# Convolution and state-space stages of an early-fusion model: coefficients as weights, and rows handed over through memory

### Which function is being tuned?

```python
dA = (1.0 + dtA / 2) / (1.0 - dtA / 2)
Ct = B[None] * C / (1.0 - dtA / 2) * dt[:, None]
V = jnp.exp(jnp.log(dA)[:, :, None] * l)               # 256 channels, 64 states, l = 0..511
K = 2.0 * jnp.einsum('chn,hnl->chl', Ct, V).real       # c = 16 sequences: the image rows
txt = relu(relu(x_txt[..., None] @ w1 + b1) @ w2 + b2) @ w3 + b3     # the text rows
h = jnp.concatenate([K, txt], axis=1)                  # (16, 384, 512)
h = h + ssd(layernorm(h))                              # 32 heads, chunks of 64 rows, out_w and out_b at its end
```

### What was edited?

In the convolution stage the coefficient products Wa become the weights (64 columns) and V1 and V2 are streamed (128 columns). Even channels of a group go to output partitions 0 to 63, odd ones to 64 to 127. ScalarE copies the group into a double-buffered tile, and eight transfers a group write it as rows to a new array h0 in memory. The last text projection moves here too, and stores its rows to h0. The state-space stage loads its tiles from h0, three deep, without transposes and copies. GpSimd's addition of the output bias to h now waits for the normalised rows of the same tile.

```diff
 # tok_phase, tensor
-                for h in range(HG):
-                    o = psK[u][:, h * 64:h * 64 + 64]
-                    r = wa[:, u, h].rearrange("p l c -> p (l c)")
-                    pe.matmul(o, v1[:, u, h, :], r, start=True, stop=False)
-                    last = pe.matmul(o, v2[:, u, h, :], r, start=False, stop=True)
+                for q in range(HG // 2):
+                    for v, begin in ((v1, True), (v2, False)):
+                        for two in range(2):
+                            h = 2 * q + two
+                            last = pe.matmul(psK[u][64 * two:64 * two + 64, L0 * q:L0 * q + L0],
+                                             wa[:, u, h].rearrange("p l c -> p (l c)"), v[:, u, h, :],
+                                             start=begin, stop=not begin)
 # tok_phase, scalar
-                act.activation(hT[:, :, :, bass.ds(g * HG, HG)],
-                               psK[u][:, :].rearrange("p (h l c) -> p c l h", h=HG, l=L1), ACT.Copy)\
-                   .then_inc(k_copied, 1)
+                if lap is not None:
+                    act.wait_ge(stored[u], 16 * 2 * L1 * lap)
+                act.activation(kept[:, u].rearrange("p q n -> p (q n)"), psK[u][:, :], ACT.Copy).then_inc(k_copied, 1)
 # tok_phase, sync
+            txt.store(sp)
+            def step(g, u):
+                sp.wait_ge(k_copied, g + 1)
+                group = rows[:, bass.ds(g * HG, HG), :].rearrange("c (q two) (l n) -> two l c q n", two=2, l=L1)
+                for two in range(2):
+                    for l in range(L1):
+                        at = 64 * two + 16 * l
+                        sp.dma_start(group[two, l], kept[at:at + 16, u]).then_inc(stored[u], 16)
 # TextStates, tensor (scalar copies each to a tile, sync stores it)
+        for b in range(B):
+            if b >= 2:
+                pe.wait_ge(self.rows_copied, b - 1)
+            pe.matmul(self.psR[b % 2][:, :], self.h2[:, TXT * b:TXT * b + TXT], self.w3b[:, :], start=True, stop=True)\
+              .then_inc(self.rows_in_psum, 1)
 # ssd_phase, sync
             def load(s, d):
-                k, b = s.slot(d, 3), s.lap(d, 3)
-                if k < 2:
-                    sp.dma_start(hTt[:, k], hT[:, bass.ds(b, 1), :, k * P:k * P + P].rearrange("p a l t -> p (a l) t"))\
-                      .then_inc(tile_loaded[k], 16)
-                else:
-                    sp.dma_start(txs[:, :], h2T[:, bass.ds(b * P, P)]).then_inc(tile_loaded[2], 16)
+                sp.dma_start(h[:, s.slot(d, 3), :], hin_v[:, bass.ds(s.t(d), 1), :].rearrange("p a n -> p (a n)"))\
+                  .then_inc(h_loaded[s.slot(d, 3)], 16)
 # ssd_phase, gpsimd, head
-                pool.tensor_tensor(hb[:, s.slot(d, 6), :], h[:, s.slot(d, 2), :], orow[:, :], ALU.add).then_inc(hb_ready, 1)
+                pool.wait_ge(xn_ready, s.t(d + 1))
+                pool.tensor_tensor(hb[:, s.slot(d, 6), :], h[:, s.slot(d, 3), :], orow[:, :], ALU.add).then_inc(hb_ready, 1)
 # ssd_phase, vector, stats
-                dve.wait_ge(h_copied, s.t(d + 1))
+                dve.wait_ge(h_loaded[s.slot(d, 3)], 16 * (s.lap(d, 3) + 1))
 # ssd_phase, scalar: h_copy is gone; tensor: h_rows is gone
-                if s.live(2):
-                    h_rows(s, 2)
 # ssd_phase, tensor, before the transposes of Y
-                    if s.live(2):
-                        pe.wait_ge(h_copied, s.t(3))
+                    pe.wait_ge(proj_copied, s.t() + 1 if s.live(0) else s.t())
+                    if s.live(0):
+                        pe.wait_ge(dA_ready, s.t(1))
```

More of the change, by code:

```diff
@@ L94, with __init__ @@
 class TextStates:
-    def __init__(self, nc, mem, ctx, h2T, w1, b1, w2, b2, pos):
+    def __init__(self, nc, mem, ctx, w1, b1, w2, b2, pos, w3b, rows):
         sem = lambda name: mem.sem("txt_" + name)
         sb = lambda name, shape, dt=F32: ctx.enter_context(nc.sbuf_tensor("txt_" + name, shape, dt))
-        self.h2T, self.sources, self.n = h2T, (w1, b1, w2, b2, pos), B * TXT
-        self.p, self.h1 = sb("pos", [P, self.n], I32), sb("h1T", [P, self.n])
+        self.sources, self.rows, self.n = (w1, b1, w2, b2, pos, w3b), rows, B * TXT
+        self.p, self.h1, self.h2 = sb("pos", [P, self.n], I32), sb("h1T", [P, self.n]), sb("h2T", [65, self.n])
         self.cols = sb("cols", [P, 2])
-        self.b2c, self.w2 = sb("b2", [64, 1]), sb("w2", [P, 64])
+        self.b2c, self.w2, self.w3b = sb("b2", [64, 1]), sb("w2", [P, 64]), sb("w3_b3", [65, D])
+        self.out = sb("rows", [P, 2, D])
         self.ps = ctx.enter_context(nc.psum_tensor("txt_ps", [64, self.n], F32))
-        self.loaded, self.h1_ready, self.h2_ready, self.ones_set = (
-            sem("loaded"), sem("h1_ready"), sem("h2_ready"), sem("ones_set"))
+        self.psR = [ctx.enter_context(nc.psum_tensor(f"txt_psR{i}", [P, D], F32)) for i in range(2)]
+        self.loaded, self.h1_ready, self.h2_in_psum, self.h2_ready, self.ones_set, self.rows_in_psum, self.rows_copied = [
+            sem(n) for n in ("loaded", "h1_ready", "h2_in_psum", "h2_ready", "ones_set", "rows_in_psum", "rows_copied")]
+        self.stored = [sem(f"stored{i}") for i in range(2)]
     def sync(self, sp):
-        w1, b1, w2, b2, pos = self.sources
+        w1, b1, w2, b2, pos, w3b = self.sources
         sp.dma_start(self.p[:, :], row(pos)).then_inc(self.loaded, 16)
@@ L115, in sync, with store @@
         sp.dma_start(self.w2[:, :], w2).then_inc(self.loaded, 16)
+        sp.dma_start(self.w3b[:, :], w3b).then_inc(self.loaded, 16)
+    def store(self, sp):
+        for b in range(B):
+            sp.wait_ge(self.rows_copied, b + 1)
+            sp.dma_start(self.rows[b, TOK:SEQ, :], self.out[:, b % 2, :]).then_inc(self.stored[b % 2], 16)
     def gpsimd(self, pool):
-        pool.memset(self.h2T[64:65, :], 1.0).then_inc(self.ones_set, 1)
-        pool.wait_ge(self.ones_set, 1)
+        pool.memset(self.h2[64:65, :], 1.0).then_inc(self.ones_set, 1)
     def scalar(self, act):
-        act.wait_ge(self.loaded, 80)
+        act.wait_ge(self.loaded, 96)
         act.activation(self.h1[:, :], self.p[:, :], ACT.Relu, bias=self.cols[:, 1:2], scale=self.cols[:, 0:1])\
            .then_inc(self.h1_ready, 1)
-        act.wait_ge(self.h2_ready, 1)
-        act.activation(self.h2T[0:64, :], self.ps[:, :], ACT.Relu, bias=self.b2c[:, :])
+        act.wait_ge(self.h2_in_psum, 1)
+        act.activation(self.h2[0:64, :], self.ps[:, :], ACT.Relu, bias=self.b2c[:, :]).then_inc(self.h2_ready, 1)
+        for b in range(B):
+            act.wait_ge(self.rows_in_psum, b + 1)
+            if b >= 2:
+                act.wait_ge(self.stored[b % 2], 16 * (b // 2))
+            act.activation(self.out[:, b % 2, :], self.psR[b % 2][:, :], ACT.Copy).then_inc(self.rows_copied, 1)
     def tensor(self, pe):
@@ L132, in tensor, with tok_phase @@
                              start=True, stop=True)
-        last.then_inc(self.h2_ready, 1)
-def tok_phase(nc, mem, hT, c_ri, c_ir, log_dt, inv_a_real, a_imag, b_re, b_im, sign, text):
+        last.then_inc(self.h2_in_psum, 1)
+        pe.wait_ge(self.h2_ready, 1)
+        pe.wait_ge(self.ones_set, 1)
+        for b in range(B):
+            if b >= 2:
+                pe.wait_ge(self.rows_copied, b - 1)
+            pe.matmul(self.psR[b % 2][:, :], self.h2[:, TXT * b:TXT * b + TXT], self.w3b[:, :], start=True, stop=True)\
+              .then_inc(self.rows_in_psum, 1)
+def tok_phase(nc, mem, h_out, c_ri, c_ir, log_dt, inv_a_real, a_imag, b_re, b_im, sign, text):
     sem = lambda name: mem.sem("tok_" + name)
@@ L149, in tok_phase @@
         pr, pi = sb("G_re", [P, TOK, L1]), sb("G_im", [P, TOK, L1])
-        flat = [hT[:, 2 * i:2 * i + 2].rearrange("p c l h -> p (c l h)") for i in range(4)]
-        first = hT[:, 8].rearrange("p l h -> p (l h)")
+        products, first = sb("products", [P, 4, 8 * TOK]), sb("dA", [P, 2 * TOK])
+        flat = [products[:, i, :] for i in range(4)]
+        kept = sb("K", [P, 2, HG // 2, L0])
         ex = sb("exps", [P, 2, TOK])
@@ L158, in tok_phase @@
             sem(n) for n in ("loaded", "exp_done", "factors_ready", "K_ready", "K_copied", "C_loaded", "W_products")]
-        txt = TextStates(nc, mem, ctx, *text)
+        stored = [sem(f"stored{i}") for i in range(2)]
+        rows = h_out.rearrange("(c r) n -> c r n", r=SEQ)
+        txt = TextStates(nc, mem, ctx, *text, rows)
         block = ctx.enter_context(nc.Block())
@@ L176, in _ @@
             sp.dma_start(x2[:, :, :], c_ir).then_inc(c_loaded, 16)
+            txt.store(sp)
[6 more added lines that the diff above has]
+                        sp.dma_start(group[two, l], kept[at:at + 16, u]).then_inc(stored[u], 16)
+            with sp.Fori(0, GROUPS // 2) as i:
+                for u in range(2):
+                    step(2 * i + u, u)
+            for u in range(2):
+                sp.wait_ge(stored[u], 16 * 2 * L1 * (GROUPS // 2))
+                sp.wait_ge(txt.stored[u], 16 * (B // 2))
         @block.scalar
```

(74 more changed lines are left out.)

### Where does the old version spend its time?

One profiled execution on the slowest core, in us unless ns is written; L12 is line 12 of the kernel. 1 busy time (PEld: TensorE's weight loads), 2 busy tenths in 40 slices (PEclk: granted clock), 3 DMA queues, 4 the chain that ended last, 5 costly groups with the idle time before them and its releaser, 6 DMA issues. The chain is left out here.

```text
span 3762.1 us, 67324 instructions
## 1 busy us (share of the span) xinstructions
PE 3177.4 (84%) x23439; PEld 1978.6 (53%) x23440; DVE 2257.3 (60%) x4288; ACT 1358.5 (36%) x2527; POOL 1400.5 (37%) x1501
## 2 busy tenths in 40 slices
PE   1997999999899945999999399999999457379899
PEld 0995555555555522444444166666666457234444
DVE  8664555565556568999997466666665655612122
ACT  0002433444344443777777233333332621011111
POOL 0003444454444404666665011111111011756565
PEclk6556999999999967999999699999999555689999
DMA  1001000000000040111110211111110456245455
GB/s 63 0 0 37 22 21 19 27 19 27 19 21 24 21 158 28 43 42 39 42 42 28 104 38 52 52 49 52 51 35 28 134 180 223 105 156 195 165 197 171
DMA packets 125838, 256.55 MB, mean 68 GB/s; under 512 B 21915, under 2 KB 42027, under 8 KB 122479
## 3 DMA queue, kind: packets, MB, share of 16 engines
q1 hardware_dynamic: 99960, 170.44, 13.2%
q0 software_dynamic: 25664, 82.99, 6.7%
HBM read 147.86 MB, written 100.27 MB: 66 GB/s over the span
## 5 line engine op out<-in xcount | busy, mean ns | idle before, releaser
L2611 PE MATMUL exp_ps<-expert_weights,exp_xT 128*128 x880 | 399.4, 597 | 1.6 <-ACT exp_xT L2563 1.6
L1075 POOL TENSOR_TENSOR ffn_val<-ffn_val,ffn_gate 128x512 f32<-128x512 f32 x192 | 244.1, 1271 | 193.9 <-DVE ffn_val L1190 167.4
L2585 DVE SCALAR_TENSOR_TENSOR exp_result<-exp_ps,gates_of_places,exp_row_pair 128x512 f32<-128x512 f32 x110 | 82.6, 751 | 348.7 <-PE exp_ps L2611 348.7
L780 PEld LDWEIGHTS ssd_ps<-ssd_x_dt,ssd_mixing_matrix 64*64 64x64 f32 x6144 | 205.1, 136 | 164.9 <-issue 164.7
L453 POOL TENSOR_TENSOR ssd_dA_steps<-ssd_dA,ssd_causal 128x2048 f32<-128x2048 f32 x48 | 187.7, 3911 | 258.4 <-DVE ssd_dA L591 258.4
L1767 PE MATMUL att_ps<-att_x_parts,att_qkv_ternary 128*128 128x384 bf16 x1536 | 271.3, 327 | 2.8 <-DVE att_x_parts L1629 2.5
L2611 PEld LDWEIGHTS exp_ps<-expert_weights,exp_xT 128*128 128x128 f32 x880 | 159.6, 191 | 161.3 <-issue 161.3
L2563 ACT ACTIVATE exp_xT<-exp_ps 128x512 f32<-128x512 f32 x110 | 65.7, 597 | 481.4 <-PE exp_ps L2601 481.4
L780 PE MATMUL ssd_ps<-ssd_x_dt,ssd_mixing_matrix 64*64 64x16 f32 x6144 | 232.9, 209 | 0.0
L771 PE MATMUL ssd_ps<-ssd_out_wT,ssd_YT 128*128 128x512 f32 x384 | 217.7, 651 | 9.0 <-DVE ssd_mixing_matrix L619 8.3
L209 PE MATMUL tok_ps<-tok_Wa,tok_V 128*128 128x64 f32 x512 | 162.4, 421 | 68.7 <-DVE tok_Wa L315 68.7
(11 more groups left out here) (398 smaller groups left out, 6909.1 us busy)
## 6 DMA issues: line engine op xcount, KB each, us to landing
h<-ssd_result SPq DMA_DIRECT2D x48, 256.0 KB, 2.1
ffn_h<-h SPq DMA_DIRECT2D x48, 256.0 KB, 2.6
h<-ffn_result SPq DMA_DIRECT2D x48, 256.0 KB, 2.0
att_h<-h SPq DMA_DIRECT2D x16, 768.0 KB, 6.2
att_h_again<-h SPq DMA_DIRECT2D x16, 768.0 KB, 5.0
first_rows<-att_result SPq DMA_DIRECT2D x48, 256.0 KB, 2.1
rt_h<-first_rows SPq DMA_DIRECT2D x48, 256.0 KB, 3.9
first_rows<-rt_xn SPq DMA_DIRECT2D x48, 256.0 KB, 2.0
```

The costliest lines, as they stand in the source:

```text
L780: last = pe.matmul(PY[r, HD * hh:HD * hh + HD], M[r, hh, :], xdt[r, p, HD * hh:HD * hh + HD], start=True, stop=True)
L1075: tt(vp[:, s.slot(0, 2), c], vp[:, s.slot(0, 2), c], gp[:, c], ALU.mult).then_inc(product_ready, 1)
L2611: last = pe.matmul(Y[s.slot()][:, :], xT[:, s.slot(0, 2), k, :], wall[:, k, bass.ds(e, 1), :].rearrange("p a n -> p (a n)"), start=(k == 0 ...
```

### What were the times without the change?

| what | value |
|---|---|
| median of 3 runs | 3753.71 us |
| the profiled execution's own time | 3763.82 us |
| its span | 3762.1 us |
| mean granted TensorE clock | 0.871 of full speed |
| TensorE busy over the span | 3177.4 us (84%) |
| VectorE busy | 2257.3 us (60%) |
| ScalarE busy | 1358.5 us (36%) |
| GpSimd busy | 1400.5 us (37%) |
| convolution stage, main loop | about 88 to 307 us |
| state-space stage | about 307 to 1357 us |

### What was expected?

TensorE was taken to set the pace in the convolution stage and to be the limit in the state-space stage. The terms were 3754 - 80 + 3 + 82 + 87 = 3846 us, predicted as 3845 us, range 3720 to 3905.

### Did it help?

Slower: a run takes 2.8% more time than it did.

| | before | after |
|---|---|---|
| median | 3758.32 us (4 runs, 3753.62 to 3764.51) | 3868.52 us (4 runs, 3854.46 to 3870.05) |
| ratio | | 1.0284, 95% interval 1.0253 to 1.0315 |
| span of the profiled execution | 3762.1 us | 3852.7 us |
| start of the state-space stage | 308.4 us | 233.8 us |
| its last result | 1358.0 us | 1446.2 us |

The kernel became 110 us slower by the medians and 90.6 us slower by the two profiled executions (the profiled one after is the fastest of its four, and the one before, 3763.82 us, lies above its median). One stage gained, the next lost more than twice that, and the rest stayed.

A forecast was written before the change was run, and what follows sets the result against it.

The forecast's parts named there:

- The convolution stage gains about 77 us: Convolution stage: 32 groups save about 80 us once VectorE stops waiting for TensorE, less some 3 us of last stores.
- TensorE would fall under VectorE's pace: Convolution stage: with overlapping halves or a higher clock, TensorE takes less than VectorE's roughly 4.2 us a group, saving about 80 us.
- the small stores would hide, but for 3 us: Convolution stage: the 256 small stores and the text rows moved there hide, except some 3 us of last stores.
- The state product moves from 6.1 to 8.6 us: State-space stage: GpSimd's new wait delays the state product, +2.5 us of wait per tile before 0.8 us of removed transposes.
- the +82: State-space stage: 2.5 us more wait per tile less 0.8 us of transposes, 1.7 us over 48 tiles, +82 us.
- The clock falls behind an idle of 4 us: State-space stage: TensorE's idle of 4 us lowers its clock in most tiles, about +1.8 us each, +87 us.
- The other side: State-space stage: clock holds, wait grows only 1.5 us a tile; stage gives +34 us, kernel 3711 us; faster had chance 0.18.

### Why was the prediction right?

The main cause of the measured outcome is a wait that the change gave to GpSimd in the state-space stage: h-plus-bias (the addition of the output bias to h) waits for the normalised rows. The next instruction of its queue, the decayed x (x times its decays), is then held up, and TensorE stands before the state product, the matmul that reads the decayed x. With only this wait moved back to the loading of h, the kernel took 3647.78 us instead of 3868.52, which is 3% under the kernel before. With this one line alone put into the kernel before, it took 3955.37 us (one run) instead of 3758.86, the median of the kernel before beside it. The forecast was 3845 us, from 3720 to 3905; the time was 3868.52.

- **The convolution stage gains about 77 us** (80 less 3 for the last stores). It gained 74.6 us, from 308.4 to 233.8. The step that TensorE would fall under VectorE's pace was right: on TensorE a group of eight channels went from 6.75 us to 1.97 us at the fast clock and 3.68 us at the slow one, and VectorE needs 4.1. VectorE finished its last group 83 us earlier, where 80 was forecast. The step that the small stores would hide, but for 3 us, was not quite right. Eight issues of 0.53 us a group set a pace of 4.27 us for what leaves the stage, ScalarE waited 111.9 us in all for stores to land, and the time from VectorE's end to the next stage grew by 8 us.
- **The state product moves from 6.1 to 8.6 us after the start of the segment sums**, the matmuls that open a tile. It moved to 8.60 us in the tile shown. The chain was the one foreseen: VectorE's mixing (the products that fill the mixing matrix) and normalising, then GpSimd's h-plus-bias and decayed x. Two of its terms were off and nearly cancelled: h-plus-bias took 1.69 us for 1.4, the decayed x 1.05 us for 1.5. The wait before the state product grew over the stage from 52.1 to 180.9 us, +129 us where 120 was forecast, and the work removed from TensorE was 47.8 us where about 40 was. That +81 meets the +82 so closely is luck, as the two errors cancel; and TensorE's other waits, which the forecast left alone, shrank by 14.5 us. With these the waits and the removed work come to +66.5 us, 15 less than forecast.
- **The clock falls behind an idle of 4 us, +87 us.** In a typical tile TensorE idled 3.93 us, the granted clock went from 1.00 (2.4 GHz) to 0.72 in the 3.3 us behind it, and the projections, matmuls of that stretch, took 2.34 us where they take 1.25 us at 1.00. Over the stage the records that stayed took 96 us more than before, so the term was 9 us too small. The fill-in matmuls settle that this is the idle time's doing and not contention: with three useless matmuls per tile in the idle time, and the wait as it was, the kernel took 3754.54 us, 114 us less. How the cost of the wait divides depends on what it is compared with. Against the kernel without the wait, the changed one has 82 us more of TensorE's own records (993.8 against 911.7) and 124 us more of its idle time, together the 206 us by which their spans differ; the slower records are two fifths of the loss. The useless matmuls gave back 114 us (103 us by the profiled spans), more than these 82, because they also raised the clock above that of the kernel without the wait (0.97 against 0.95 over the stage). The Trainium skill, "TensorE: Matmul & The Clock Gate", section HAM oscillation (HAM is its name for what sets the granted clock), describes a loop that loses the fast clock again in each turn because TensorE waits for a transfer in it; here a wait for GpSimd does the same, and the 0.72 after 3.80 us without work agrees.
- **The other side** (a wait only 1.5 us longer and no fall of the clock, 3711 us) did not come about, because neither condition held: the wait was 2.5 us longer, the clock fell.
- **The loads from memory and the shorter TensorE queue**, to which the forecast gave no cost, did no harm. With them and without the wait the state-space stage took 1006.5 us, against 1049.6 before; the removed transposes and text projections, 47.8 us of TensorE's work, brought 43 us.

Where the blocked instruction stood mattered, not that it waited. With h-plus-bias still waiting for the normalised rows, but placed behind the decayed x, the kernel took 3598.16 us (one run), the best of all, with no TensorE wait for the decayed x. That is 50 us better than with the wait removed. With it removed, TensorE is busy the same 912 us in the stage, and 47.5 us of its wait before the state product remain: the decayed x still stands behind h-plus-bias. GpSimd also adds the bias while VectorE mixes, and VectorE is busy 588.9 us in the stage, against 514.0 with the new order; what this share is worth by itself was not tested.

By the profiled spans the kernel lost 90.6 us where the terms of the forecast add up to 92; by the medians it lost 110. The difference is open: the profiled execution of the changed kernel took 3854.46 us and the other three 3867 to 3870, and no trace of these was taken.

### What carries over to other kernels?

A wait in an in-order queue is paid by whatever stands behind it, so for each new wait look at the next instruction of that engine and at who waits for that one; an add that nobody needs soon belongs behind the work that somebody does. When such a wait empties TensorE for about 4 us in each turn of a loop, count the slower records behind it as well: here they cost 82 us beside 124 us of idle time. When a stage is freed of its limit, count the transfers it issues, not only their bytes.

### What did the runs show of the hardware that was not expected?

- Useless matmuls can pay. 288 more records, 131.5 us of TensorE work, made the changed kernel 114 us faster: with an idle time of 1.28 us in a tile the granted clock stayed at 1.00, with 3.93 us it did not. It still was no faster than the kernel before (ratio 0.9997).
- A busy TensorE is not always a fast one. In the convolution loop before it was busy 218.59 of 220.40 us at a granted clock of 0.50; after the change it was busy 47.51 of 80 us at 0.85. No run shows which part of the change did this.
- Issuing has a pace of its own: transfers of 32 KB from 16 partitions went out 0.53 us apart, though each landed 1.6 us after its issue and the whole loop moved only 61 GB/s, with the DMA engines a third busy.
- VectorE and GpSimd slowed each other clearly. VectorE's mixing (two operands in SBUF, 128x512) took 1094 ns on average before, when GpSimd worked beside it, and 695 ns after, when GpSimd stood waiting. With only the wait removed from the changed kernel it was 1072 ns again:

```profile
L619 DVE TENSOR_TENSOR ssd_mixing_matrix<-ssd_decay_matrix,ssd_CB_masked 128x512 f32<-128x512 f32 x192 | 203.1, 1094 | 27.1 <-ACT ssd_decay_matrix L533 25.1
```

```profile
L649 DVE TENSOR_TENSOR ssd_mixing_matrix<-ssd_decay_matrix,ssd_CB_masked 128x512 f32<-128x512 f32 x192 | 133.2, 695 | 65.8 <-ACT ssd_decay_matrix L565 62.4
```

The first is of the kernel before, the second of the one after (costliest groups: busy us, mean ns of one | idle before, releaser). The Trainium skill, "SBUF — State Buffer", section SBUF: two separate sides, says that a VectorE instruction with two SBUF inputs and a GpSimd instruction that reads SBUF shut each other out; the 1094 against 695 ns agree.
